# Routing stage of a two-layer transformer kernel: centring moved into the weights, the remainder onto TensorE, the last quarter's gates into the next stage

### What is the reference?

```python
h = h + _L0_ffn_ref(_layernorm(h, axis=-1), router_w, w1, b1, w2, b2)

def _moe(tokens, router_w, w1, b1, w2, b2):
    logits = tokens @ router_w.T
    probs = softmax(logits, axis=-1)
    rw, re = top_k(probs, 2)
    rw = rw / maximum(rw.sum(-1, keepdims=True), 1e-12)
    combine = zeros((N, E)).at[arange(N)[:, None], re].set(rw)
    out = tokens
    for e in range(E):
        y = gelu(tokens @ w1[e] + b1[e]) @ w2[e] + b2[e]
        out = out + combine[:, e:e + 1] * y
    return out
```

### Which lines change?

Routing no longer centres the tokens. It scales the raw tokens by the reciprocal standard deviation, with the variance taken from the sum of squares less the mean square, and the centring matrix (identity less 1/64) is multiplied into the experts' first weights, the router and the residual matrix. The turn is now a matrix product into an open accumulation; ScalarE copies it rounded (high) and whole (full), TensorE subtracts the rounded tile with a minus identity, and ScalarE copies what is left (low). The router's products take the whole tile once. The last quarter's logits go to SBUF, and its gate steps run in the experts' bodies 0 to 3. The gates lie in memory by group, so a store is two transfers a part instead of eight and a load two instead of one. The warm-up products ahead of the experts are split in 8 and 6.

```diff
...
+def choice_turn(nc, pe, C, P, k, to):
+    pe.wait_ge(C.step_done, (k + 1) * STEPS)
+    for i in range(2):
+        last = nc.tensor.transpose(to[:, i * T:(i + 1) * T], C.gates[k % 2][:, i * 128:(i + 1) * 128],
+                                   P["ident"][0:T, 0:T])
+    last.then_inc(C.turned, 1)
+def choice_high(nc, act, C, k, ps):
+    act.wait_ge(C.turned, k + 1)
+    nc.scalar.activation(C.high[k % 2][:, :], ps, ACT.Copy).then_inc(C.copied, 1)
+def choice_low(nc, dve, C, k, ps):
+    dve.wait_ge(C.copied, k + 1)
+    nc.vector.tensor_tensor(C.low[k % 2][:, :], ps, C.high[k % 2][:, :].bitcast(F32), ALU.subtract).then_inc(C.rested, 1)
+def choice_store(queue, C, P, k, quarter, part, which):
+    n = QB // GB // 2
+    for i in range(2):
+        at = quarter * 2 * n + i * n
+        queue.dma_start(P["gates"][which, at:at + n].rearrange("g e b t -> (g e b) t"),
+                        part[k % 2][:, i * T:(i + 1) * T].bitcast(F32)).then_inc(P["gates_stored"][quarter], 16)
...
+                def moments(t):
+                    q = t % 2
+                    if t >= 2:
+                        dve.wait_ge(normed, t - 1)
+                    nc.vector.tensor_reduce(total[q][:, :], group(t), axis=AX_X, op=ALU.add).then_inc(summed, 1)
+                    dve.wait_ge(summed, t + 1)
+                    nc.vector.scalar_tensor_tensor(out=mean_square[q][:, :], in0=total[q][:, :], scalar=-1.0 / D,
+                                                   in1=total[q][:, :], op0=ALU.mult,
+                                                   op1=ALU.mult).then_inc(mean_squared, 1)
+                    dve.wait_ge(squared, t + 1)
+                    nc.vector.tensor_reduce(power[q][:, :], halves(square[q][:, :], RB), axis=AX_X,
+                                            op=ALU.add).then_inc(power_ready, 1)
+                def scale(t):
+                    q = t % 2
+                    dve.wait_ge(rstd_ready, t + 1)
+                    if t >= 2:
+                        dve.wait_ge(turned, t - 1)
+                    nc.vector.scalar_tensor_tensor(out=halves(scaled[q][:, :], RB), in0=group(t), scalar=float(D) ** 0.5,
+                                                   in1=over(rstd[q][:, :], D), op0=ALU.mult,
+                                                   op1=ALU.mult).then_inc(normed, 1)
                 for t in range(NRG + 1):
                     if t < NRG:
...
+                        moments(t)
                     if t >= 10 and t % PER == 2:
-                        rest_gates(t // PER - 2)
+                        k = t // PER - 2
+                        choice_low(nc, dve, C, k, ps_gates[k % 2][:, 0:2 * T])
                     if t >= 6 and t % PER == 2:
-                        take_top(t // PER - 1)
+                        k = t // PER - 1
+                        dve.wait_ge(scored, (k + 1) * PER)
+                        choice_top(nc, dve, C, P, k, ps_logit[k][0:T, 0:QB * NE])
                     if t >= 6 and t % PER == 3:
...
+                        choice_next(nc, dve, C, P, t // PER - 1)
+                    if t >= 8 and t % PER == 0:
+                        choice_weigh(nc, dve, C, t // PER - 2)
+                    if t == 1:
+                        dve.wait_ge(weights_copied, 2)
+                        nc.vector.tensor_tensor(P["up_low"][:, :], ps_gates[0][:, :], P["up_high"][:, :].bitcast(F32),
+                                                ALU.subtract).then_inc(up_split, 1)
                     if t >= 1:
...
+                        scale(t - 1)
+                choice_low(nc, dve, C, NQ - 2, ps_gates[NQ % 2][:, 0:2 * T])
             @block.scalar
             def _(act):
+                def square_group(t):
+                    if t >= 2:
+                        act.wait_ge(power_ready, t - 1)
+                    nc.scalar.activation(square[t % 2][:, :], P["h"][:, t * RB * D:(t + 1) * RB * D],
+                                         ACT.Square).then_inc(squared, 1)
                 def copy_turned(t):
+                    q = t % 2
                     act.wait_ge(turned, t + 1)
                     if t >= 2:
+                        act.wait_ge(stored[q], 64 * (t // 2))
+                    nc.scalar.activation(high[q][:, :], ps_turn[q][:, 0:PAIRS * T], ACT.Copy).then_inc(copied, 1)
+                    if t >= 2:
                         act.wait_ge(scored, t - 1)
...
+                    nc.scalar.activation(full[q][:, :], ps_turn[q][:, 0:PAIRS * T], ACT.Copy).then_inc(full_copied, 1)
+                def copy_rest(t):
+                    q = t % 2
+                    act.wait_ge(deducted, t + 1)
+                    nc.scalar.activation(low[q][:, :], ps_turn[q][:, 0:PAIRS * T], ACT.Copy).then_inc(rested, 1)
+                square_group(0)
+                square_group(1)
+                nc.scalar.activation(minus[:, :], P["ident"][:, :], ACT.Copy, scale=-1.0).then_inc(weights_copied, 1)
+                act.wait_ge(centred, 1)
+                nc.scalar.activation(P["up_high"][:, :], ps_gates[0][:, :], ACT.Copy).then_inc(weights_copied, 1)
+                nc.scalar.activation(router[:, :], ps_gates[1][:, 0:2 * NE], ACT.Copy).then_inc(weights_copied, 1)
+                act.wait_ge(C.half_set, 1)
+                for t in range(NRG):
+                    if t >= 6 and t % PER == 2:
+                        choice_weights(nc, act, C, t // PER - 1)
+                    copy_turned(t)
+                    if t + 2 < NRG:
+                        square_group(t + 2)
+                    if t >= 1:
+                        copy_rest(t - 1)
+                    if t >= 8 and t % PER == 0:
+                        k = t // PER - 2
+                        choice_high(nc, act, C, k, ps_gates[k % 2][:, 0:2 * T])
+                copy_rest(NRG - 1)
+                act.wait_ge(P["gates_stored"][0], 64)
+                choice_high(nc, act, C, NQ - 2, ps_gates[NQ % 2][:, 0:2 * T])
+                act.wait_ge(scored, NRG)
+                nc.scalar.activation(P["last_logits"][:, :], ps_logit[NQ - 1][0:T, 0:QB * NE], ACT.Copy)
             @block.gpsimd
             def _(pool):
-                nc.gpsimd.memset(half[:, :], 0.5).then_inc(half_set, 1)
+                nc.gpsimd.memset(C.half[:, :], 0.5).then_inc(C.half_set, 1)
                 for t in range(NRG):
-                    norm_rstd(nc, pool, L, P["norm_consts"], t, t % 2)
+                    q = t % 2
+                    pool.wait_ge(mean_squared, t + 1)
+                    nc.gpsimd.tensor_tensor(mean_square[q][:, :], mean_square[q][:, :], P["norm_consts"][1][:, 0:RB],
+                                            ALU.add).then_inc(variance_ready, 1)
+                    pool.wait_ge(power_ready, t + 1)
+                    pool.wait_ge(variance_ready, 2 * t + 1)
+                    nc.gpsimd.tensor_tensor(variance[q][:, :], power[q][:, :], mean_square[q][:, :],
+                                            ALU.add).then_inc(variance_ready, 1)
+                    pool.wait_ge(variance_ready, 2 * t + 2)
+                    nc.gpsimd.tensor_tensor(rstd[q][:, :], variance[q][:, :], P["norm_consts"][0][:, 0:RB],
+                                            ALU.pow).then_inc(rstd_ready, 1)
                     if t == 2:
                         pool.wait_ge(loaded, 16 * WEIGHT_LOADS)
-                        nc.gpsimd.memset(P["sel"][:, :].bitcast(F32), 0.0).then_inc(up_split, 1)
+                        nc.gpsimd.memset(P["sel"][:, :].bitcast(F32), 0.0).then_inc(sel_cleared, 1)
                         nc.gpsimd.tensor_copy(P["stack_ident"][:, :], P["stack_raw"][:, :])
                     if t == 4:
-                        pool.wait_ge(up_split, 1)
+                        pool.wait_ge(sel_cleared, 1)
                         nc.gpsimd.tensor_copy(P["sel"][0:2 * NE, :], P["sel_raw"][:, :])
...
                 def turn(t):
-                    pe.wait_ge(L.normed, t + 1)
+                    pe.wait_ge(normed, t + 1)
                     if t >= 2:
                         pe.wait_ge(rested, t - 1)
                     for m in range(PAIRS):
-                        last = nc.tensor.transpose(ps_turn[t % 2][:, m * T:(m + 1) * T],
-                                                   xn[t % 2][:, m * 128:(m + 1) * 128], P["ident"][0:T, 0:T])
+                        last = nc.tensor.matmul(ps_turn[t % 2][:, m * T:(m + 1) * T],
+                                                scaled[t % 2][:, m * 128:(m + 1) * 128], P["ident"][0:T, 0:T],
+                                                start=(m == 0), stop=False, skip_group_check=True)
                     last.then_inc(turned, 1)
+                def deduct(t):
+                    pe.wait_ge(copied, t + 1)
+                    pe.wait_ge(full_copied, t + 1)
+                    nc.tensor.matmul(ps_turn[t % 2][:, 0:PAIRS * T], minus[:, :], high[t % 2][:, :], start=False,
+                                     stop=True, skip_group_check=True).then_inc(deducted, 1)
```

(186 more changed lines are left out.)

96 lines of the change are left out of this document (8 added, 88 removed).

### Where does the old version spend its time?

The page is one execution under the profiler, slowest core; times in us unless marked ns, Lnnn a source line. Parts: engine busy times, 40 slices in busy tenths (PEclk is TensorE's granted clock), DMA queues, the critical chain, the costliest instruction groups (busy, mean ns, idle before and its releaser), DMA issues. The chain is left out here.

```text
span 895.1 us, 20035 instructions
## 1 busy us (share of the span) xinstructions
PE 795.3 (89%) x5712; PEld 591.2 (66%) x5712; DVE 596.2 (67%) x1469; ACT 456.2 (51%) x1060; POOL 232.1 (26%) x328
## 2 busy tenths in 40 slices
PE   6978565639999998399999999999997999999997
PEld 3658555638888886144545445454546999999996
DVE  1786888627888887055555556555564888888886
ACT  4870222116666665256565565655555555555563
POOL 3542655301222223411111111111111232323232
PEclk9997655559999999599999999999997999999999
DMA  9900233410211212421222222122210111111111
GB/s 178 196 14 1 53 71 80 86 33 8 52 44 45 49 45 52 103 59 54 78 54 71 61 61 70 53 76 56 69 28 14 28 27 35 26 35 26 35 26 36
DMA packets 109808, 49.09 MB, mean 55 GB/s; under 512 B 93607, under 2 KB 108923, under 8 KB 109772
## 3 DMA queue, kind: packets, MB, share of 16 engines
q1 hardware_dynamic: 108788, 48.45, 23.9%
q10 hardware_dynamic: 696, 0.18, 0.1%
q0 software_dynamic: 288, 0.02, 0.0%
HBM read 28.94 MB, written 13.37 MB: 47 GB/s over the span
## 5 line engine op out<-in xcount | busy, mean ns | idle before, releaser
L104 POOL TENSOR_TENSOR ln_variance<-ln_power,norm_consts 96x4 f32<-96x4 f32 (+1 forms) x80 | 25.1, 314 | 405.6 <-DVE ln_power L98 405.5
L1253 ACT ACTIVATE attn<-at_scores 96x768 f32<-96x768 f32 x128 | 96.4, 802 | 38.5 <-PE at_scores L1177 38.5
L1291 DVE COPY xm<-at_xm 128x384 f32<-128x384 f32 x64 | 35.7, 557 | 106.3 <-PE at_xm L1163 106.3
L1177 PE MATMUL at_scores<-xm,x_scored 64*96 64x384 f32 x512 | 99.7, 508 | 3.7 <-issue 3.0
L107 POOL TENSOR_TENSOR ln_rstd<-ln_variance,norm_consts 96x4 f32<-96x4 f32 (+1 forms) x80 | 97.1, 1214 | 6.3
L1184 PE MATMUL at_ax<-attn,x_tokens 96*64 96x384 f32 x512 | 95.3, 493 | 0.0
L1295 DVE COPY attn_x<-at_ax 128x384 f32<-128x384 f32 x128 | 70.7, 555 | 34.6 <-PE at_ax L1184 31.2
L1020 DVE TENSOR_TENSOR gated<-hidden,ex_gate 128x384 f32<-128x384 f32 x128 | 69.2, 550 | 33.4 <-ACT hidden L988 21.7
L1492 PE MATMUL la_y<-down_low,hidden_high 128*128 128x256 f32 (+1 forms) x384 | 83.1, 298 | 0.0
L1492 PE MATMUL la_y<-down_high,hidden_high 128*128 128x256 f32 (+1 forms) x384 | 78.4, 286 | 0.4 <-DVE chosen_output L1633 0.4
L1492 PE MATMUL la_y<-down_high,hidden_low 128*128 128x256 f32 (+1 forms) x384 | 77.8, 284 | 0.0
(11 more groups left out here) (161 smaller groups left out, 1763.3 us busy)
## 6 DMA issues: line engine op xcount, KB each, us to landing
x_projected<-xt_dram SPq DMA_DIRECT2D x64, 96.0 KB, 2.4
x_scored<-xt_dram SPq DMA_DIRECT2D x64, 96.0 KB, 2.4
image<-in_x SPq DMA_DIRECT2D x8, 441.0 KB
xs<-ln_high SPq DMA_DIRECT2D x32, 96.0 KB, 2.3
xs<-ln_low SPq DMA_DIRECT2D x32, 96.0 KB, 2.3
xn_dram<-ln_out SPq DMA_DIRECT2D x32, 96.0 KB, 1.7
xt_dram<-ln_turned SPq DMA_DIRECT2D x64, 48.0 KB, 2.0
x_tokens<-xn_dram SPq DMA_DIRECT2D x32, 96.0 KB, 2.1
```

Source lines behind the costliest of these rows:

```text
L1177: last = nc.tensor.matmul(ps_s[b % 2][0:T, bank(s)], x[q][side(s), b * T:(b + 1) * T], mv, start=True, stop=True)
L1253: nc.scalar.activation(attn[b][:, :].rearrange("p (s n) -> p s n", s=2), ps_s[b % 2][0:T, :].rearrange("p (s n) -> p s n", s=2)[:, :, 0:CH ...
L1291: nc.vector.tensor_copy(m[q][:, k * GT:(k + 1) * GT], ps_m[:, bank(0)]).then_inc(even_copied, 1)
```

### How fast was the old version?

| what | value |
|---|---|
| median of 3 runs (lowest, highest) | 896.92 us (895.82 to 898.23) |
| profiled execution: time, span | 896.97 us, 895.1 us |
| PE, DVE, ACT, POOL busy, share of the span | 89%, 67%, 51%, 26% |
| first sum of the routing stage | starts at 92.65 us |
| 92.6 to 181.6 us, routing groups: PE, DVE, ACT, POOL busy | 54.3, 68.5, 19.4, 44.3 us, granted clock 0.51 |
| 181.6 to 201.4 us, end of routing: PE, DVE busy | 6.1, 6.7 us, granted clock 0.54 |
| 211.4 to 340 us, experts: PE, DVE busy | 128.6, 105.2 us, granted clock 1.00 |

### What was expected?

Routing groups were taken as bound by GpSimd (3.4 us) or a ScalarE and turn ring (3.5 us). Groups 18 us less, routing's end 11 less, experts 5 more: 24 us less, 873 us, range 864 to 884.

### Did it help?

Run time went up by 0.75%.

The change made the kernel slower: 903.68 us, median of 4 runs (900.59 to 904.59), against 896.37 us (4 runs) for the kernel before, measured beside it; ratio 1.0075, 95% interval 1.0059 to 1.0091. 873 us were forecast. The traced execution took 900.59 us, the fastest of the four, with a span of 898.2 us.

| stretch | before | after | difference |
|---|---|---|---|
| up to routing's first sum | 92.65 | 91.55 | -1.1 |
| routing: first sum to the last router product | 88.6 | 99.7 | +11.1 |
| from there to the experts' first product | 20.2 | 9.9 | -10.3 |
| experts: first product to last residual product | 149.7 | 152.7 | +3.0 |
| the rest | 543.9 | 544.4 | +0.5 |

What follows compares the result with a forecast made beforehand.

Steps and rivals of the forecast that it cites:

- The wait for ScalarE goes: Routing groups: centring and remainder leave VectorE, and with them its wait for ScalarE; all sixteen groups become 18 us shorter.
- a ring of ScalarE's four passes and the turn at 3.5 us: Routing, plain group: four ScalarE passes (about 2.0 us) plus turning products (1.4 us) bind, so a plain group gains little.
- The turning products take 1.4 us: Routing, each group: TensorE's products that turn the scaled tokens, estimated at 1.4 us at the half clock.
- The gate steps partly hide behind GpSimd: Routing groups: gate steps that stretched VectorE's chain now partly hide behind GpSimd's work; 9 us of them still show.
- Filling takes 6 us: Routing: 6 us of filling, counted beside sixteen groups at 3.5 us and 9 us of visible gate steps.
- the 71 us forecast for the groups: Routing: sixteen groups at 3.5 us, 6 us of filling and 9 us of gate steps; 18 us less than before.
- GpSimd needs 2.02 + 0.56 + 0.56 us: Routing, each group: GpSimd's operations with a second small add, about 3.4 us a group with gaps.
- 11 us less behind the last group: End of routing: gate steps and two rounds of stores go, leaving about 9 us of 19.9 before the experts' first product.
- The experts pay 5 us: Experts' first bodies: 11 gate steps and the weighing on VectorE stretch them by about 6 us, of which 5 count.
- The way named for ending slower: Experts: TensorE at half clock doubles four 6 us bodies, routing's new ring saves nothing; about 905 us, slower chance 0.03.

### Why was the prediction wrong?

The main cause of the loss is the order in which ScalarE issues its work. In the changed kernel the square of a later group stands behind the copies of the turned group, and VectorE takes the power sum of the later group before it scales the next one. Each group therefore runs through scaling, turn, two copies, square and power one after the other, 4.81 us, where 3.54 us were needed before. With the square moved ahead of the copies, one line and no work less, the kernel took 882.9 us, 1.5% less than the kernel before on the same chip (895.9), where the changed kernel took 899.8 to 904.6; the power sum's wait for the square fell from 36.6 to 8.4 us over the sixteen groups. VectorE's order, the power sum ahead of the scaling, closes the other end of the ring; whether turning that round would have done as well was not tried.

Point by point:

- **The wait for ScalarE goes, and a plain group is bound by GpSimd at 3.4 us or by a ring of ScalarE's four passes and the turn at 3.5 us.** This is the step that failed. VectorE's wait for ScalarE was 11.8 us over the groups and became 36.6. The prediction dropped VectorE from the path of a group, but the square ties it in: scaling (0.74 us) and power (0.60) stand in the same ring as the turn, two copies and the square. What was counted of the ring measured 3.47 us (turn 2.06, copies 0.76, square 0.65), near 3.5 by luck, since the turn was put too low and the fourth pass, the copy of the remainder, is not in the ring. The 1.34 us left out make the group 4.81 us: 18 us over the fourteen intervals between the first fifteen scalings, against 3.5 us each.
- **The turning products take 1.4 us.** Mis-sized: 2.06 us from the first product to the copy. With transposes put back in the changed order this term became 0.94 us, the plain group 3.69 us and the kernel took 889.6 us: what the turn costs passes whole into the plain group, because it stands in the ring.
- **The gate steps partly hide behind GpSimd, and 9 us of them still show.** From the first scaling to the fifteenth there are 86.5 us, and fourteen plain intervals would be 67.3; so 19.2 us of gate steps show. By the same count 23 us showed before. GpSimd was not the limit that they could hide behind. In a ring that VectorE closes itself, each step that it does in between lengthens the ring: the three intervals that hold a quarter's steps take 7.6, 7.5 and 6.4 us instead of 4.8.
- **Filling takes 6 us.** Right: what lies ahead of the first scaling and behind the fifteenth is 13.2 us, where 6 us and two groups at 3.5 were counted. So of the 71 us forecast for the groups, which took 99.7, the plain group missed by 18 and the gate steps by 10.
- **GpSimd needs 2.02 + 0.56 + 0.56 us.** It needed 1.66 + 0.39 + 0.20, and never set the pace.
- **11 us less behind the last group.** Right in size: 10.3 us less by the traces, from 20.2 to 9.9. But the gate steps are only a part of it: with the last quarter's gates put back at the end of routing this stretch took 14.1 us. What else shortened it (fewer transfers, split warm-up products) was not separated.
- **The experts pay 5 us.** Right in kind: 3.0 us in one trace, 4.9 in a second, where the clock was still low in the first body. With the last quarter's gates put back into routing the kernel took 904.1 us beside 902.8 on the same chip; so this part gains little if anything, but it does not make the loss.
- **The way named for ending slower** had the clock dropping in the experts and a ring that saves nothing. The first body at the lower clock did occur in one of the traced executions, and cost 2 us, not the 24 forecast for it; the ring did worse than save nothing. Its terms (24 us more, 11 less, from 897) also add up to about 910 us and not to 905, so it is luck that 905 lies near the measured 903.7.

The sum as it came out, by the traces: -1.1 ahead of routing, +11.1 in the groups, -10.3 behind them, +3.0 in the experts, +0.5 after; 3.1 us by the spans. The first term is hardly the change's: in two other executions of the same kernel routing began 0.4 and 1.0 us later. The medians lie further apart, by 7.3 us, since the traced execution was the fastest of its four. Of what separates it from the slower ones, the clock in the first body made 2 us in the one that was traced; the rest, and what makes that clock differ from one execution to the next, stays open.

Even with the order mended the kernel stood at 882.9 us, 10 us above the forecast. ScalarE's first copy then waited 24.9 us for stores of the remainder two groups earlier and 23.5 us for the turn; whether a counter of its own for each tile's stores, or more buffers, would remove the first wait was not tried.

The Trainium skill, TensorE: Matmul & The Clock Gate, section "Architectural detail: the array is 16× 32×32, not 1× 128×128", says that ScalarE's and VectorE's queues are strictly first in, first out. The trace agrees: the square was ready to run for the whole of the 4.60 us that ScalarE idled in front of the copy, and ran only after it.

### What carries over to other kernels?

When work moves from one engine to another, write down each engine's order of issue and follow one group through all of them; a ring is the sum over every queue that it passes, and an operation whose inputs are long there still waits for whatever stands ahead of it. Put what depends on nothing ahead of what waits for another engine. A wait column that goes from 0.2 to 36.6 us on an otherwise unchanged line is the place to look first.

### What did the runs show of the hardware?

- Four full fp32 products took 2.02 us where four transposes of the same tiles took 0.90 us, both at the granted clock of 0.50: eight recorded products against four.
- The same kernel entered the experts at a granted clock of 0.87 in one execution and 0.50 in another (200 to 205 us); 0.87 is a mean of both levels, 0.69 up to 202 us and 1.00 after it. In both, TensorE had run eight large products, then stood idle for 3.42 and 3.05 us at the barrier, and run six more. The kernel before ran sixteen in one go there, and was at 1.00 in that stretch.
- GpSimd's add over 96x8 elements took 0.20 us while VectorE was idle, as at 137.00 us of the trace after (198 ns on average for the mean-square add), and 0.58 us at times while VectorE scaled, as at 140.29, beside the scaling that starts at 140.13:

```profile
137.00 0.20 POOL L760 TENSOR_TENSOR ln_mean_square<-ln_mean_square,norm_consts 96x8 f32<-96x8 f32 x1 [0.86 <-DVE ln_mean_square L669]
...
140.13 0.68 DVE L681 SCALAR_TENSOR_TENSOR ln_scaled<-h,ln_rstd 96x512 f32<-96x512 f32 x1
140.29 0.58 POOL L764 TENSOR_TENSOR ln_variance<-ln_power,ln_mean_square 96x8 f32<-96x8 f32 x1 [3.10 <-DVE ln_power L673]
```

  Beside a gate step of 0.41 us that starts at 133.77, the add at 133.93 took 0.31 us; in both cases it ended 0.06 us after VectorE's operation. The Trainium skill, SBUF — State Buffer, section "SBUF: two separate sides", says that a VectorE operation with two inputs in SBUF, where it starts first, holds the port pair that it shares with GpSimd until it ends, against a GpSimd operation that reads SBUF. The trace agrees: the scaling has two such inputs, and the slow add starts inside it.
